# GpSimd's norm and sums between the groups, and the attention's products in the next group's second slot

## The chip, the cores and the metric

One core of one Trainium2 chip runs the whole program. The metric is the device time of one execution in microseconds; a kernel's figure is the median over several executions. A profile comes from one more execution of the same program and has a time of its own.

## The reference, cut to what matters

`x` and `ctx` hold 16 sequences of 128 tokens with 128 features. A block with cross-attention by correlation comes first, then an attention whose three inputs come out of tree-routed feed-forward layers:

```python
x = x + xattn(layernorm(x), ctx, ctx)       # correlation by FFT, the 9 best lags, softmax over them,
                                            # v rolled and weighted, @ Wo + bo
x = x + ffn(layernorm(x))

def ffn(x):
    q, k, v = fff(x, q_*), fff(x, k_*), fff(x, v_*)
    attn = softmax(einsum('bqd,bkd->bqk', q, k) / sqrt(128))
    return einsum('bqk,bkd->bqd', attn, v)

def fff(x, node_w, node_b, w1, b1, w2, b2): # a tree of depth 4 picks one of 16 leaves for each token
    sel = one_hot(leaf)
    hidden = relu(einsum('nd,ldh->lnh', x, w1) + b1) * sel     # 16 leaves of 64 units
    return einsum('lnh,lho->no', hidden, w2) + sel @ b2
```

## The kernel before, in words

The 16 sequences go in four groups of 4, so that a tile is 128 x 512. Everything is in SBUF; the five engines each run an instruction list written out by hand (`block.sync`, `gpsimd`, `tensor`, `scalar`, `vector`), and they meet only at semaphores. An engine works its list strictly in order, so where a call stands in a list decides what queues up behind it.

The bulk of a group is 24 steps: three trees (q, k, v) with eight pairs of leaves. `hidden_units` (lines 594 to 625) is one unit: three matmuls of 512 columns (fp32 split into a high and a low part) into one of two banks `hid_ps`, with a fourth matmul for the steps that have no mask. `leaf_outputs` (627 to 651) multiplies the result with the second layer, three matmuls that add up in `mlp_ps[tree % 2]`. TensorE runs four units ahead of the leaf outputs (`AHEAD`): at step s it does the unit of step s + 4 and then the leaf outputs of s; at the last two steps and behind the loop (698 to 739) it does the first four units of the next group j.

Between a unit and its leaf output stand, for masked steps: VectorE's `mask_units` (1103 to 1112; adds the bias, applies the mask, writes one of three buffers `gated`), ScalarE's `relu_hi` (817, the high part, `masked_hi`) and `relu_full` (827), and GpSimd's `subtract_high` (452 to 458, `masked_lo`, the low part). A unit needs the bank of the unit two before it, so it waits for that unit's `gated`; `mask_units` needs a buffer that GpSimd's subtraction of three steps before has freed. Steps without a mask (the first eight of group 0, the first four of the other groups) need no GpSimd: there VectorE's `split_masked` makes the low part (1114 to 1123). Masks are rows that GpSimd's `take_leaves` (424) packs, SP stores to DRAM and loads back spread out (346 to 363).

The other work is laid into the steps by the two tables `FIRST` (group 0) and `LATER` (42 to 49): for group j the second half of the first block (lag weights, their spectrum, `agg_product`, the output projection, `residual`, the second norm in Newton steps on VectorE at 964 to 972, the turn of the normed x (`turn_x2` on TensorE, `take_x2` on ScalarE, at `xturn`), the routing products (`route`, lines 580 to 587), the paths and `select_leaf`), and for group i = g + 2 its first half (spectra of x, q, correlation, best lags, exponentials).

GpSimd's list (460 to 473): the subtractions of each step; in group 0 also `add_output_bias(2)` ahead of step 9 (x + bo for group 2, read by `residual`), `norm_x(3)` ahead of step 16 (the first norm of group 3: six small instructions, 405 to 416, and four slices of 128 x 128, line 421) and `add_output_bias(3)` ahead of step 19; at the last step `take_leaves` for the next group.

The attention of group g: scores at step 18 or 20 into `turn[2]` (`attention_scores`, 673), VectorE's `softmax_max` (1125), ScalarE's `softmax_exps` (844, four exponentials with an accumulator read each), then `turn_probs` (681, four transposes into `turn[2]`) ahead of the leaf outputs of step 23, ScalarE's `take_probs` (850) at step 23; behind the loop `take_output(g, 2)` (833) copies v out of `mlp_ps[0]`, `turn_v` (653) turns it into `mlp_ps[0]`, `take_turned_v` (840) copies it out, and `attend(g)` (687) multiplies, the last thing on TensorE in a group. VectorE's `attention_out` (1131) adds the result to x, two sequences at the end of the group and two at step 0 of the next; SP then stores them. The last group has a tail of its own (`turn_last_v`, `attend_last`).

The core of TensorE's end of a group (730 to 734):

```python
                if j is not None:
                    hidden_units(j, AHEAD - 2)
                    turn_v(g)
                    hidden_units(j, AHEAD - 1)
                    attend(g)
```

Of the kernel before, what the change touches and what calls it, by code (L numbers as in the profile page):

```python
# [12 lines left out]
GROUPS = BATCH // G  # L13
# [6 lines left out]
PAIRS = LEAVES // 2  # L20
STEPS = TREES * PAIRS
# [19 lines left out]

FIRST = dict(ninth=0, ninth_off=1, weigh=2, lag_sum=3, turn=3, wspec=5, prod2=(6, 7), agg=9, scale=10, outproj=11,
             residual=12, mean1=13, rstd1=14, norm1=15, xturn=16, split=17, route=17, decide=18, path=19, select=20,
             x=7, q=9, prod=(10, 11), corr=13, top=16, less8=17, scores=20, smax=21, pturn=23,
             ninth2=19, ninth2_off=22, weigh2=23)
LATER = dict(lag_sum=2, turn=1, wspec=3, prod2=(4, 5), agg=7, scale=8, outproj=9,
             residual=10, mean1=11, rstd1=12, norm1=13, xturn=14, split=15, route=16, decide=17, path=18, select=19,
             x=5, q=7, prod=(8, 9), corr=11, top=14, less8=15, scores=18, smax=20, pturn=23,
             ninth2=18, ninth2_off=21, weigh2=22)
AHEAD = 4  # L50
BUFFERS = 6
# [91 lines left out]
def build(nc, x, ctx, consts, proj, bias3, bo, w1, w2, sel_rows, b1, node_w, node_b, out, leaf_rows):  # L143
    with ExitStack() as stack:
# [57 lines left out]
        prod = sb("prod", [P, G, D])  # L202
# [180 lines left out]
        def _(pool):  # L383
# [76 lines left out]
            norm_x(2)  # L460
            for g in range(GROUPS):
                for s in range(STEPS):
                    if g == 0:
                        if s == PAIRS + 1:
                            add_output_bias(2)
                        if s == 2 * PAIRS:
                            norm_x(3)
                        if s == 2 * PAIRS + 3:
                            add_output_bias(3)
                    if MASKED[g, s] is not None:  # L470
                        subtract_high(g, s)
                    if g + 1 < GROUPS and s == STEPS - 1:
                        take_leaves(g + 1)

        @block.tensor
        def _(pe):
# [150 lines left out]
            def leaf_outputs(g, s):  # L627
                tree, pair = divmod(s, PAIRS)
                buf = s % BUFFERS
                dst = mlp_ps[tree % 2]  # L630
                if pair == 0:
                    pe.wait_ge(w2_split, tree + 1)
                    pe.wait_ge(sel_w_done, TREES + 1)
                    if tree == 2:
                        pe.wait_ge(mlp_done, TREES * g + 1)
                    if g == 0 and tree < 2:

                        pe.wait_ge(k_done, GROUPS)
                        pe.wait_ge(v_done, GROUPS)
                    nc.tensor.matmul(dst[:], b2_w[:, tree], leaf_sel[g % 2][:], start=True, stop=False)  # L640
                pe.wait_ge(masked_hi_done, STEPS * g + s + 1)
                nc.tensor.matmul(dst[:], w2_hi[:, tree, pair], masked_hi[:, buf], start=False, stop=False)  # L642
                nc.tensor.matmul(dst[:], w2_lo[:, tree, pair], masked_hi[:, buf], start=False, stop=False)  # L643
                if MASKED[g, s] is None:
                    pe.wait_ge(masked_lo_done, plain_steps(g, s))
                else:
                    pe.wait_ge(gated_lo_done, MASKED[g, s])
                last = nc.tensor.matmul(dst[:], w2_hi[:, tree, pair], masked_lo[:, buf], start=False,  # L648
                                        stop=pair == PAIRS - 1)
                if pair == PAIRS - 1:  # L650
                    last.then_inc(mlp_ready, 1)
# [42 lines left out]
            def group(g):  # L694
                j = g + 1 if g + 1 < GROUPS else None
                i = g + 2 if g + 2 < GROUPS else None
                at = FIRST if g == 0 else LATER
                for s in range(STEPS):
                    if s + AHEAD < STEPS:
                        hidden_units(g, s + AHEAD)  # L700
                    if j is not None:
                        if s == at["turn"]:
                            turn_lag_weights(j)
                        if s == at["wspec"]:
                            lag_spectra(j)
                        if s == at["agg"]:
                            aggregate(j)
                        if s == at["outproj"]:
                            project_out(j)
                        if s == at["xturn"]:  # L710
                            turn_x2(j)
                        if s == at["route"]:
                            route(j)
                        if s == at["path"]:
                            follow_paths(j)
                    if i is not None:
                        if s == at["x"]:
                            x_spectra(i, turn[2])
                        if s == at["q"]:
                            project_x(i, q_bank(i))  # L720
                        if s == at["corr"]:
                            correlate(i)
                    if s == at["pturn"]:
                        turn_probs(g)
                    leaf_outputs(g, s)
                    if s == at["scores"]:
                        attention_scores(g)
                    if j is not None and s in (STEPS - AHEAD, STEPS - AHEAD + 1):
                        hidden_units(j, s + AHEAD - STEPS)
                if j is not None:  # L730
                    hidden_units(j, AHEAD - 2)
                    turn_v(g)
                    hidden_units(j, AHEAD - 1)
                    attend(g)
                else:
                    turn_last_v(0)
                    turn_last_v(1)
                    attend_last(0)
                    attend_last(1)
# [36 lines left out]
        def _(act):  # L776
# [77 lines left out]
            def group(g):  # L854
                j = g + 1 if g + 1 < GROUPS else None
                i = g + 2 if g + 2 < GROUPS else None
                at = FIRST if g == 0 else LATER
                for s in range(STEPS):
                    if g == 0 and s == 1:
                        lag_exps(1)  # L860
                    if s + AHEAD < STEPS:
                        relu_hi(g, s + AHEAD)
                    if j is not None and s in (STEPS - AHEAD, STEPS - AHEAD + 1):
                        relu_hi(j, s + AHEAD - STEPS)
                    if s == PAIRS:
                        take_output(g, 0)
                    if s == 2 * PAIRS:
                        take_output(g, 1)
                    if j is not None:
                        if s == at["turn"]:  # L870
                            take_lag_weights(j)
                        if s == at["xturn"]:
                            take_x2(j)
                    if i is not None:
                        if s == at["x"]:
                            take_x_spectra(i, turn[2])
                        if s == at["less8"] + 1:
                            lag_exps(i)
                    if s == at["smax"] + 1:
                        softmax_exps(g)  # L880
                    if s == at["pturn"]:
                        take_probs(g)
                    if s + AHEAD < STEPS:
                        relu_full(g, s + AHEAD)
                take_output(g, 2)
                if j is not None:
                    relu_hi(j, AHEAD - 2)
                    take_turned_v(g)
                    relu_hi(j, AHEAD - 1)
                else:  # L890
                    act.wait_ge(v_half_turned_ps[0], 1)
                    copy(v_sb[:, 0:2], by_seq(hid_ps[0])[:, 0:2]).then_inc(v_half_turned[0], 1)
# [58 lines left out]
        def _(dve):  # L951
# [201 lines left out]
            def group(g):  # L1153
# [3 lines left out]
                for s in range(STEPS):  # L1157
                    if g == 0:
                        if s == at["ninth"]:
                            found = ninth_lag(1)  # L1160
                        if s == at["ninth_off"]:
                            dropped = drop_ninth(found)
                        if s == at["weigh"]:
                            lag_weights(1, dropped)
                    elif s == 0:
                        attention_out(g - 1, (2, 3))
                    if j is not None:
                        if s == at["lag_sum"]:
# [46 lines left out]
                if j is not None:  # L1215
                    split_masked(j, AHEAD - 2)
                    split_masked(j, AHEAD - 1)
                    attention_out(g, (0, 1))
                else:
                    last_attention_out()  # L1220

# [88 lines left out]
```

## Time and profile before

| | us |
|---|---|
| median of 3 runs | 243.66 (242.01 to 243.98) |
| the profiled execution | 243.31 |
| span of its profile, first to last instruction | 241.5 |
| TensorE busy | 218.7 (91%) |
| VectorE busy | 156.6 (65%) |
| ScalarE busy | 143.0 (59%) |
| GpSimd busy | 137.4 (57%) |

The span is the time between the first and the last instruction on the core; the execution around it took 1.8 us more. PE is TensorE, PEld its weight loads, DVE VectorE, ACT ScalarE, POOL GpSimd, SP the queue that issues most DMAs. Line numbers in the trace (L457) are those of the kernel before; a line that several calls share, such as the copy at L778, is told apart by the tiles that it writes and reads, with buffer numbers left out (`w_raw` is also the name under which qT, kT, vT, v_sb, probs and probsT appear, as they lie in its space). Ends of matmuls are modelled.

### The profile page before, as it was taken

The numbers are of one execution on the slowest core, as the hardware profiler recorded it, in microseconds if no ns is written. First come the engines' busy times: TensorE is split into PE (matmuls) and PEld (weight loads), VectorE is DVE, ScalarE is ACT, GpSimd is POOL, SyncE is SP. The second block draws the span as 40 slices with busy tenths as digits, with TensorE's granted clock in tenths as the row PEclk, the third lists the DMA queues.
The fourth block names the chain that finished last, engine by engine and source line by source line (L and its number), as shares of the span: only waits on it lengthen the run. The fifth ranks groups of instructions, "written<-read, shape, count | busy, mean of one in ns | idle before, by whom it ended". The sixth has DMA issues, their size and how long they took to land.

```text
span 241.5 us, 3560 instructions
## 1 busy us (share of the span) xinstructions
PE 218.7 (91%) x1113; PEld 175.8 (73%) x1113; DVE 156.6 (65%) x406; ACT 143.0 (59%) x284; POOL 137.4 (57%) x131
## 2 busy tenths in 40 slices
PE   7779887999999769799999997999979979999983
PEld 6677775787888457587888675878857858888862
DVE  3639777796679554677589878467697626455522
ACT  3326653655825356656644596487447764888861
POOL 4390707587757975017735656066646830989860
PEclk9999999999999959999999999999999999999999
DMA  6998000038300000493110000853300019340001
GB/s 210 312 302 274 0 0 3 16 91 171 87 6 0 0 0 3 104 216 88 52 38 0 0 0 20 182 124 86 90 0 0 0 58 222 106 112 2 3 0 43
DMA packets 19171, 18.24 MB, mean 76 GB/s; under 512 B 1360, under 2 KB 18032, under 8 KB 19152
## 3 DMA queue, kind: packets, MB, share of 16 engines
q1 hardware_dynamic: 18960, 17.83, 29.3%
q10 hardware_dynamic: 192, 0.18, 0.3%
q8 instruction: 9, 0.15, 0.3%
q14 instruction: 10, 0.08, 0.1%
HBM read 16.56 MB, written 1.44 MB: 75 GB/s over the span
## 4 chain that ended last, share of the span: by engine, by line
PE 67%; DVE 15%; ACT 8%; issue 5%; POOL 3%; DVEq 0%; POOLq 0%
PE hid_ps L615 7%; PE hid_ps L616 7%; PE hid_ps L617 7%; PE mlp_ps L642 7%; PE mlp_ps L648 7%; PE mlp_ps L643 6%; DVE gated L1110 3%; ACT masked_hi L825 3%; PE turn_ps L536 2%; ACT w_raw L847 2%; PE turn_ps L537 2%; PE mlp_ps L481 2%; PE turn_ps L508 2%; PE hid_ps L624 2%; PE turn_ps L678 2%
## 5 line engine op out<-in xcount | busy, mean ns | idle before, releaser
L457 POOL TENSOR_TENSOR masked_lo<-gated,masked_hi 128x512 fp32r<-128x512 f32 x76 | 97.0, 1290 | 70.4 <-ACT gated L831 69.4
L825 ACT ACTIVATE masked_hi<-gated 128x512 fp32r<-128x512 f32 x76 | 47.9, 630 | 56.1 <-DVE gated L1110 55.9
L1110 DVE SCALAR_TENSOR_TENSOR gated<-hid_ps,b_col,w_raw 128x512 f32<-128x512 f32 x76 | 56.5, 748 | 33.5 <-PE hid_ps L617 30.0
L831 ACT ACTIVATE gated<-gated 128x512 f32<-128x512 f32 x76 | 47.0, 618 | 0.0
L615 PE MATMUL hid_ps<-x_hi,w_hi 128*128 128x512 f32 x96 | 39.6, 413 | 2.7 <-DVE gated L1110 2.2
L642 PE MATMUL mlp_ps<-masked_hi,w_hi 128*128 128x512 f32 x96 | 41.7, 434 | 0.0
L648 PE MATMUL mlp_ps<-masked_lo,w_hi 128*128 128x512 f32 x96 | 38.6, 402 | 0.8 <-POOL masked_lo L457 0.8
L643 PE MATMUL mlp_ps<-masked_hi,w_lo 128*128 128x512 f32 x96 | 38.3, 399 | 0.0
L616 PE MATMUL hid_ps<-x_lo,w_hi 128*128 128x512 f32 x96 | 38.2, 398 | 0.0
L617 PE MATMUL hid_ps<-x_hi,w_lo 128*128 128x512 f32 x96 | 38.1, 396 | 0.0
L1121 DVE SCALAR_TENSOR_TENSOR masked_lo<-hid_ps,masked_hi 128x512 fp32r<-128x512 f32 x20 | 13.8, 689 | 17.6 <-ACT masked_hi L825 17.3
L615 PEld LDWEIGHTS hid_ps<-x_hi,w_hi 128*128 128x128 f32 x96 | 18.3, 191 | 8.4 <-DVE gated L1110 3.9
L432 POOL TENSOR_TENSOR w_lo<-w_raw,w_hi 128x1024 fp32r<-128x1024 f32 x6 | 14.2, 2378 | 16.5 <-DVE sel_both L1236 7.2
L648 PEld LDWEIGHTS mlp_ps<-masked_lo,w_hi 128*128 128x128 f32 x96 | 18.3, 191 | 5.7 <-POOL masked_lo L457 1.2
L643 PEld LDWEIGHTS mlp_ps<-masked_hi,w_lo 128*128 128x128 f32 x96 | 18.4, 192 | 4.1 <-issue 0.7
L642 PEld LDWEIGHTS mlp_ps<-masked_hi,w_hi 128*128 128x128 f32 x96 | 18.4, 192 | 4.0 <-ACT masked_hi L825 0.7
L617 PEld LDWEIGHTS hid_ps<-x_hi,w_lo 128*128 128x128 f32 x96 | 18.2, 189 | 4.3
L616 PEld LDWEIGHTS hid_ps<-x_lo,w_hi 128*128 128x128 f32 x96 | 18.3, 190 | 3.8
L825 ACT ACTIVATE masked_hi<-hid_ps 128x512 fp32r<-128x512 f32 x20 | 11.9, 597 | 11.9 <-PE hid_ps L624 11.9
L536 PE MATMUL turn_ps<-table,prod 128*128 128x128 f32 x64 | 12.6, 278 | 1.7 <-DVE prod_swap L1017 1.7
L537 PE MATMUL turn_ps<-table,prod_swap 128*128 128x128 f32 x64 | 12.4, 275 | 0.0
L536 PEld LDWEIGHTS turn_ps<-table,prod 128*128 128x128 f32 x64 | 10.1, 191 | 2.6 <-DVE prod_swap L1017 2.0
(140 smaller groups left out, 323.7 us busy)
## 6 DMA issues: line engine op xcount, KB each, us to landing
w_raw<-leaf_rows_dram SPq DMA_DIRECT2D x38, 256.0 KB, 4.6
w_raw<-w_dram SPq DMA_DIRECT2D x6, 512.0 KB, 7.0
ctx_sb<-ctx_dram SPq DMA_DIRECT2D x4, 256.0 KB, 5.2
out_dram<-x_all SPq DMA_DIRECT2D x3, 256.0 KB, 4.3
x_all<-x_dram SPq DMA_DIRECT2D x2, 256.0 KB, 4.2
x_all<-x_dram SPq DMA_DIRECT2D x1, 512.0 KB, 8.8
sel_raw<-sel_rows_dram SPq DMA_DIRECT2D x1, 432.0 KB, 9.5
leaf_rows_dram<-sel_raw SPq DMA_DIRECT2D x4, 96.0 KB, 1.7
```

The costliest lines, as they stand in the source:

```text
L457: nc.gpsimd.tensor_tensor(masked_lo[:, s % BUFFERS], gated[n % GATED_BUFFERS][:], masked_hi[:, s % BUFFERS].bitcast(F32), ALU.subtract).th ...
L536: nc.tensor.matmul(by_seq(dst)[:, b], prod[:, b], cos, start=True, stop=False)
L537: last = nc.tensor.matmul(by_seq(dst)[:, b], prod_swap[:, b], odd, start=False, stop=True)
L615: nc.tensor.matmul(dst, w1_hi[:, tree, units], x_hi, start=True, stop=False)
L616: nc.tensor.matmul(dst, w1_hi[:, tree, units], x_lo, start=False, stop=False)
L617: last = nc.tensor.matmul(dst, w1_lo[:, tree, units], x_hi, start=False, stop=masked)
L642: nc.tensor.matmul(dst[:], w2_hi[:, tree, pair], masked_hi[:, buf], start=False, stop=False)
L643: nc.tensor.matmul(dst[:], w2_lo[:, tree, pair], masked_hi[:, buf], start=False, stop=False)
L648: last = nc.tensor.matmul(dst[:], w2_hi[:, tree, pair], masked_lo[:, buf], start=False, stop=pair == PAIRS - 1)
L825: nc.scalar.activation(masked_hi[:, s % BUFFERS], source, ACT.Relu).then_inc(masked_hi_done, 1)
L831: nc.scalar.activation(buf, buf, ACT.Relu).then_inc(gated_relu_done, 1)
L1110: nc.vector.scalar_tensor_tensor(gated[n % GATED_BUFFERS][:], hid_ps[s % 2][:], b1_col[:, s:s + 1], masks[load % MASK_BUFFERS][:, (n - 1) ...
```

## The change

GpSimd's `norm_x(3)` and the two `add_output_bias` leave the steps of group 0 and stand behind `take_leaves`, between groups. On TensorE `turn_probs(g)` moves from step 23 to the end of the group, behind the next group's fourth unit, where `attend(g)` stood, and `attend(g)` moves to step 1 of the next group; the last group keeps its order. As `attend` no longer stands ahead of the next group's first leaf output, that one gets a wait for `v_turned`, since it overwrites the bank from which ScalarE copies the turned v. ScalarE's `take_probs` and VectorE's `attention_out` move along, `sum_lags` goes from step 2 to step 0, and ScalarE's `take_output` stands behind `take_x2` where both fall on one step (step 16 of group 0). The two banks for hidden units stay two.

```diff
--- before.py
+++ after.py
@@ -41,11 +41,11 @@
 
 FIRST = dict(ninth=0, ninth_off=1, weigh=2, lag_sum=3, turn=3, wspec=5, prod2=(6, 7), agg=9, scale=10, outproj=11,
              residual=12, mean1=13, rstd1=14, norm1=15, xturn=16, split=17, route=17, decide=18, path=19, select=20,
-             x=7, q=9, prod=(10, 11), corr=13, top=16, less8=17, scores=20, smax=21, pturn=23,
+             x=7, q=9, prod=(10, 11), corr=13, top=16, less8=17, scores=20, smax=21,
              ninth2=19, ninth2_off=22, weigh2=23)
-LATER = dict(lag_sum=2, turn=1, wspec=3, prod2=(4, 5), agg=7, scale=8, outproj=9,
+LATER = dict(lag_sum=0, turn=1, wspec=3, prod2=(4, 5), agg=7, scale=8, outproj=9,
              residual=10, mean1=11, rstd1=12, norm1=13, xturn=14, split=15, route=16, decide=17, path=18, select=19,
-             x=5, q=7, prod=(8, 9), corr=11, top=14, less8=15, scores=18, smax=20, pturn=23,
+             x=5, q=7, prod=(8, 9), corr=11, top=14, less8=15, scores=18, smax=20,
              ninth2=18, ninth2_off=21, weigh2=22)
 AHEAD = 4
 BUFFERS = 6
@@ -460,17 +460,16 @@
             norm_x(2)
             for g in range(GROUPS):
                 for s in range(STEPS):
-                    if g == 0:
-                        if s == PAIRS + 1:
-                            add_output_bias(2)
-                        if s == 2 * PAIRS:
-                            norm_x(3)
-                        if s == 2 * PAIRS + 3:
-                            add_output_bias(3)
                     if MASKED[g, s] is not None:
                         subtract_high(g, s)
-                    if g + 1 < GROUPS and s == STEPS - 1:
-                        take_leaves(g + 1)
+                if g + 1 < GROUPS:
+                    take_leaves(g + 1)
+
+                if g == 0:
+                    norm_x(3)
+                    add_output_bias(2)
+                if g == 1:
+                    add_output_bias(3)
 
         @block.tensor
         def _(pe):
@@ -633,6 +632,9 @@
                     pe.wait_ge(sel_w_done, TREES + 1)
                     if tree == 2:
                         pe.wait_ge(mlp_done, TREES * g + 1)
+                    if g > 0 and tree == 0:
+
+                        pe.wait_ge(v_turned, g)
                     if g == 0 and tree < 2:
 
                         pe.wait_ge(k_done, GROUPS)
@@ -720,7 +722,9 @@
                             project_x(i, q_bank(i))
                         if s == at["corr"]:
                             correlate(i)
-                    if s == at["pturn"]:
+                    if g > 0 and s == 1:
+                        attend(g - 1)
+                    if g + 1 == GROUPS and s == STEPS - 1:
                         turn_probs(g)
                     leaf_outputs(g, s)
                     if s == at["scores"]:
@@ -731,7 +735,7 @@
                     hidden_units(j, AHEAD - 2)
                     turn_v(g)
                     hidden_units(j, AHEAD - 1)
-                    attend(g)
+                    turn_probs(g)
                 else:
                     turn_last_v(0)
                     turn_last_v(1)
@@ -862,15 +866,15 @@
                         relu_hi(g, s + AHEAD)
                     if j is not None and s in (STEPS - AHEAD, STEPS - AHEAD + 1):
                         relu_hi(j, s + AHEAD - STEPS)
-                    if s == PAIRS:
-                        take_output(g, 0)
-                    if s == 2 * PAIRS:
-                        take_output(g, 1)
                     if j is not None:
                         if s == at["turn"]:
                             take_lag_weights(j)
                         if s == at["xturn"]:
                             take_x2(j)
+                    if s == PAIRS:
+                        take_output(g, 0)
+                    if s == 2 * PAIRS:
+                        take_output(g, 1)
                     if i is not None:
                         if s == at["x"]:
                             take_x_spectra(i, turn[2])
@@ -878,7 +882,7 @@
                             lag_exps(i)
                     if s == at["smax"] + 1:
                         softmax_exps(g)
-                    if s == at["pturn"]:
+                    if g + 1 == GROUPS and s == STEPS - 1:
                         take_probs(g)
                     if s + AHEAD < STEPS:
                         relu_full(g, s + AHEAD)
@@ -887,6 +891,7 @@
                     relu_hi(j, AHEAD - 2)
                     take_turned_v(g)
                     relu_hi(j, AHEAD - 1)
+                    take_probs(g)
                 else:
                     act.wait_ge(v_half_turned_ps[0], 1)
                     copy(v_sb[:, 0:2], by_seq(hid_ps[0])[:, 0:2]).then_inc(v_half_turned[0], 1)
@@ -1162,7 +1167,9 @@
                             dropped = drop_ninth(found)
                         if s == at["weigh"]:
                             lag_weights(1, dropped)
-                    elif s == 0:
+                    elif s == 2:
+                        attention_out(g - 1, (0, 1))
+                    elif s == 3:
                         attention_out(g - 1, (2, 3))
                     if j is not None:
                         if s == at["lag_sum"]:
@@ -1215,7 +1222,6 @@
                 if j is not None:
                     split_masked(j, AHEAD - 2)
                     split_masked(j, AHEAD - 1)
-                    attention_out(g, (0, 1))
                 else:
                     last_attention_out()
 
```

## Rows read from the trace of the kernel before

**Rows 1.** The page: TensorE's busy share, and its granted clock in 40 slices.
```profile
PE 218.7 (91%) x1113; PEld 175.8 (73%) x1113; DVE 156.6 (65%) x406; ACT 143.0 (59%) x284; POOL 137.4 (57%) x131
...
PEclk9999999999999959999999999999999999999999
```

**Rows 2.** Timeline of PE: start, duration, instruction, [idle before <- releaser].
```profile
79.47 0.39 PE L615 MATMUL hid_ps<-x_hi,w_hi 128*128 128x512 f32 x1
...
82.24 0.50 PE L648 MATMUL mlp_ps<-masked_lo,w_hi 128*128 128x512 f32 x1 [0.77 <-POOL masked_lo L457]
83.21 0.50 PE L615 MATMUL hid_ps<-x_hi,w_hi 128*128 128x512 f32 x1 [0.47 <-DVE gated L1110]
...
86.38 0.76 PE L584 MATMUL turn_ps<-x_hi,node_hi 128*128 128x512 f32 x1 [2.21 <-ACT x_hi L778]
...
97.69 0.39 PE L643 MATMUL mlp_ps<-masked_hi,w_lo 128*128 128x512 f32 x1
97.92 0.40 PE L648 MATMUL mlp_ps<-masked_lo,w_hi 128*128 128x512 f32 x1
99.73 0.66 PE L684 MATMUL turn_ps<-table,w_raw 128*128 128x128 f32 x4 [1.42 <-ACT w_raw L847]
...
150.43 0.66 PE L684 MATMUL turn_ps<-table,w_raw 128*128 128x128 f32 x4 [1.38 <-ACT w_raw L847]
```

**Rows 3.** Timeline of POOL in group 0, around norm_x(3).
```profile
73.59 1.29 POOL L457 TENSOR_TENSOR masked_lo<-gated,masked_hi 128x512 fp32r<-128x512 f32 x1 [0.92 <-ACT gated L831]
...
77.67 3.29 POOL L421 TENSOR_SCALAR x_norm<-x_all,mean_var,rstd 128x128 f32<-128x128 f32 x4
80.92 3.74 POOL L457 TENSOR_TENSOR masked_lo<-gated,masked_hi 128x512 fp32r<-128x512 f32 x3
84.62 1.27 POOL L398 TENSOR_TENSOR x_bo<-x_all,bo_all 128x512 f32<-128x512 f32 x1
```

**Rows 4.** Windows: length, busy us (x instructions) by engine, granted clock, DMA.
```profile
12.00:18.00 6.00, 4.51 (x36) 4.27 (x37) 2.12 (x4) 1.79 (x4) 5.56 (x10) 1.00 1.09 300
...
84.00:86.40 2.40, 0.19 (x2) 0.05 (x1) 0.73 (x2) 2.10 (x5) 2.40 (x3) 0.68 0.00 0
86.40:91.80 5.40, 5.40 (x13) 4.19 (x14) 4.15 (x13) 1.92 (x4) 3.23 (x3) 0.51 0.00 0
```

**Rows 5.** Timelines of DVE (group 0, then group 2) and of POOL (group 2).
```profile
75.80 0.75 DVE L1110 SCALAR_TENSOR_TENSOR gated<-hid_ps,b_col,w_raw 128x512 f32<-128x512 f32 x1
...
176.50 0.75 DVE L1110 SCALAR_TENSOR_TENSOR gated<-hid_ps,b_col,w_raw 128x512 f32<-128x512 f32 x1
...
178.46 0.16 DVE L968 SCALAR_TENSOR_TENSOR newton<-newton,var_eps 128x4 f32<-128x4 f32 x1
178.66 1.21 DVE L971 SCALAR_TENSOR_TENSOR rstd<-newton,rstd 128x4 f32<-128x4 f32 x1
179.80 0.74 DVE L1110 SCALAR_TENSOR_TENSOR gated<-hid_ps,b_col,w_raw 128x512 f32<-128x512 f32 x1
...
178.58 1.27 POOL L457 TENSOR_TENSOR masked_lo<-gated,masked_hi 128x512 fp32r<-128x512 f32 x1 [0.77 <-ACT gated L831]
```

**Rows 6.** Timelines of DVE and of PE in group 1, around its routing and scores.
```profile
131.51 0.74 DVE L1110 SCALAR_TENSOR_TENSOR gated<-hid_ps,b_col,w_raw 128x512 f32<-128x512 f32 x1
...
134.65 0.73 DVE L1110 SCALAR_TENSOR_TENSOR gated<-hid_ps,b_col,w_raw 128x512 f32<-128x512 f32 x1
...
136.67 0.47 PE L584 MATMUL turn_ps<-x_hi,node_hi 128*128 128x512 f32 x1 [0.18 <-ACT x_hi L778]
...
142.57 1.13 PE L678 MATMUL turn_ps<-w_raw 128*128 128x128 f32 x8 [0.24 <-ACT lag_exp L806]
```

**Rows 7.** Timelines of ACT and of POOL at the first boundary.
```profile
99.47 0.21 ACT L847 ACTIVATION_READ_ACCUMULATOR w_raw<-turn_ps,s_bias 128x1 f32 x1
...
101.13 0.60 ACT L778 ACTIVATE w_raw<-mlp_ps 128x512 f32<-128x512 f32 x1
...
107.98 1.29 POOL L457 TENSOR_TENSOR masked_lo<-gated,masked_hi 128x512 fp32r<-128x512 f32 x1 [10.97 <-ACT gated L831]
```

## The prediction, made before the changed kernel was run

> **What bounds the kernel now.** I read the page's busy shares and its row of granted clocks first: TensorE is busy 91% of the span, so what a change gives must show as TensorE idle less, or as TensorE clocked higher, and the clock is below full in one slice only [rows 1]. Then I read TensorE's timeline for instructions with idle time ahead of them. From 54 us on there are two kinds of them that this change can touch [rows 2]: three waits in a row in the first group (0.77, 0.47 and 2.21 us, at 82.24, 83.21 and 86.38), and one wait of 1.42 us at the first group boundary (99.73), repeated with 1.38 at 150.43 and once more, also 1.38, at 197.28. The idle figure is counted from a modelled end 0.39 us (0.50 after a restart) behind the start, while in a full stream one matmul starts 0.23 behind the one before (97.69 and 97.92) [rows 2], so start to start each wait loses 0.16 us more (0.27 the one behind a restart): 0.93 + 0.74 + 2.37 = 4.0 us in group 0, and 1.58 + 1.54 + 1.54 = 4.7 at the boundaries.
>
> Next, GpSimd's timeline ahead of the three waits [rows 3]. Its subtraction for step 15 ends at 74.88, and the next starts at 80.92: in between stands norm_x(3), some 6 us, 3.29 of them the four slices of L421. The subtractions for steps 16 to 18 are late by that much, VectorE's gated waits for a buffer that they free, and TensorE waits for all of them; the next wait is for x_hi, which ScalarE makes behind the late work. Then the windows [rows 4]: behind these waits the granted clock drops to 0.51 for the 5.40 us from 86.4, in which 13 matmuls run that take 13 x 0.23 = 3.0 at full clock. That is another 2.4 us. So norm_x(3) at step 16 costs 4.0 + 2.4 = 6.4 us.
>
> **Part 1: norm_x(3) and the two sums x + bo go behind take_leaves.** What goes: the 6.4 us above. What stays hidden: at the first boundary GpSimd idles 10.97 us before the first subtraction of group 1, at 107.98 [rows 7]. Norm (6.0) and one sum (1.27, as the one at 84.62) [rows 3] need 7.3 us; if the boundary becomes about 1.1 us shorter, 2.6 us are to spare. The consumers (the spectra of x at step 5, the residual at step 10) come later still. The sum for group 3 alone stands in the next gap. None of this issues a DMA, and take_leaves keeps its place ahead of it, so the stores and loads of masks are not moved. I cost this at 0; without the cover it would cost what it overruns, one for one. Removing the sum at step 9 gains nothing, as TensorE has no wait there.
>
> What is late next in group 0? Group 2 runs the same steps without a norm on GpSimd, so it is the model. VectorE's gated at 75.80 corresponds to that at 176.50, an offset of 100.70 [rows 5]. In group 2 one of the small Newton instructions lasts 1.21 us, where the one ahead of it takes 0.16; it starts 0.08 behind a subtraction on GpSimd (178.58, 1.27 long) and ends with it [rows 5]. In group 0 nothing held them, as GpSimd was in the norm; once the subtractions are back on time I expect group 2's course, hold included, and gated for step 18 at 179.80 - 100.70 = 79.10, ending about 79.85. The hidden units of step 20, which started at 79.47 [rows 2], need that bank: 79.89, a loss of 0.4. From that gated to the second one behind it group 1 takes 131.51 to 134.65 = 3.14 us, and from there to the start of the routing products 136.67 - 134.65 = 2.02 [rows 6]. So routing can start at 79.10 + 3.14 + 2.02 = 84.26. TensorE reaches it 2.8 us behind 79.89 (ten matmuls at 0.23 and four transposes), at 82.7: a wait of 1.6. In this group routing stands only one step behind the turn of x2, in the later groups two, so its wait is longer than their 0.18 [rows 6]. Last, the scores wait for the exponentials as in group 1 (0.24, start to start 0.40) [rows 6]. New losses 0.4 + 1.6 + 0.4 = 2.4. Net of part 1: 6.4 - 2.4 = 4.0 us.
>
> Here the Trainium skill bears on it (SBUF — State Buffer, section Who interferes with whom): a VectorE instruction with two SBUF inputs and a GpSimd instruction that reads SBUF exclude each other for a whole instruction. The trace agrees for the Newton instruction (1.21 us beside GpSimd's 1.27). By that rule the norm's slices, moved to the boundary, can hold up lag_w, which has two SBUF inputs; an estimate from that is one slice of 0.8 us, of which some 0.4 would reach TensorE through the masked_lo behind it, so 236.6 in place of the forecast.
>
> **Part 2: take_x2 ahead of take_output on ScalarE.** It matters only in group 0, where both stand at step 16. It takes one copy of 0.5 to 0.6 us (as that at 101.13) [rows 7] out of the way of routing; the 2.02 above, from a group without that copy, already holds it. The copy comes later, but its reader, the scores, is four steps off.
>
> **Part 3: the turn of the probabilities behind the next group's fourth unit, the attention's products in slot 1.** What goes: the three waits at L684, 4.7 us. They were there because the exponentials finish long after leaf_outputs of step 22; the last accumulator read ends at 99.68 [rows 7]. What is late next: turn_v waits for take_output(g, 2), which stands behind those exponentials on ScalarE. TensorE, no longer held, does leaf_outputs of step 23 (three matmuls) and the third unit (four) right behind 97.92: 97.92 + 8 x 0.23 = 99.8. The copy can start at about 99.6 and takes 0.60 [rows 7], so turn_v starts at 100.25: a new wait of 0.45. Then the fourth unit covers the copy of v, the turned probabilities were finished 2 us before, and the copy of them (ScalarE, behind relu_hi of the fourth unit) has a unit, a leaf output, another unit and four transposes, some 2.5 us, before attend asks for it. The new wait for v_turned, ahead of leaf_outputs of step 0, has turn_probs and a unit in front of it (1.1 us) against a relu_hi and a copy of 0.6 each that start while the fourth unit still runs: 0. If it were not covered, it would hold everything behind leaf_outputs on TensorE, at most 0.6 per boundary. On VectorE attention_out now stands in slots 2 and 3 and sum_lags in slot 0: the wait for attend_ps is ahead of gated for steps 6 and 7, but attend ends before the units of step 6 do, so nothing queues up. On SP the stores of the output go out a few us later, between loads of masks that wait for VectorE anyway. Net of part 3: 4.7 - 3 x 0.45 = 3.3 us. Bounds: 0 (the wait only moves) to 4.7.
>
> **Sum.** 4.0 + 3.3 = 7.3 us. The profiled execution took 243.31 (span 241.5); 243.31 - 7.3 = 236.0. 243.31 lies 0.35 below the median of the runs (243.66), so I put the time at 236.2, between the two bases.
>
> **Rivals.** (a) *The hold between VectorE and GpSimd doesn't come back in group 0.* Against it: group 2's steps are the same. Then gated of step 18 is as before 1.5 us sooner, routing waits some 0.5 and step 20 nothing, 1.5 us more are gained: 234.7. (b) *The clock falls again at routing.* For it: 1.6 us idle with 0.4 us shortly before and after, in the place where it fell before; it fell inside the last wait (a mean of 0.68 over the 2.40 us from 84.0) [rows 4]. Against it: 1.42 us idle at 99.73 did not lower it, and between 12 and 18 us, with TensorE busy 4.51 of 6.00, it was 1.00 [rows 4]. Price 2.4: 238.6. (c) *The boundary wait only moves*, from L684 to turn_v or v_turned, because ScalarE's queue is the limit there. For it: the exponentials are a queue of 1.4 us in front of everything. Against it: eight matmuls and one unit now lie beside it. Gain of part 3 nought: 239.5. (d) *Slower: GpSimd's norm overruns its gap at the first boundary*, so that the masked_lo of group 1 start late and TensorE waits for them. It costs what they take beyond the 2.6 us of slack, one for one, and decides once norm and sum are 2.6 + 7.3 = 9.9 us longer, 17 us in place of 7.3. Against it: the four slices take 3.29 us beside a busy VectorE [rows 3]. At that point the time is 243.3, beyond it more.
>
> **How the numbers follow.** Forecast 0.58, (a) 0.16, (b) 0.11, (c) 0.11, (d) 0.04. A measurement of this kernel tells about 1%, 2.4 us. Forecast, (a), (b) and most of (c) lie under 241.2: faster 0.91, same 0.05 ((c) together with a lower clock, (d) in part), slower 0.04. The range goes from 233.8 (a little below (a), with part 3 at its upper bound) to 239.0, which takes in (b).
>
> **What would show it.** No GpSimd L421 inside group 0's steps 16 to 19; no slice of granted clock below 9 tenths; in group 0 one wait of over 1 us, ahead of L584, and a long Newton instruction beside L457; at the three boundaries no idle ahead of L684, some 0.3 to 0.5 us ahead of L656; L457's idle at the first boundary shrunk from 10.97 to 2 to 4 us. Wrong: a low clock in group 0, a wait of over 1 us ahead of L656 or of L640, or L648 waiting for GpSimd early in group 1.

## The result, and the profile after

The changed kernel takes 235.67 us (median of 4 runs, 234.94 to 236.04), the kernel before 243.64 beside it: a ratio of 0.9701, with a 95% interval of 0.967 to 0.9732. The forecast was 236.2, with 233.8 to 239.0 as its range. The profiled execution went from 243.31 to 235.95, 7.4 us less where the sum said 7.3. One run of a kernel shown below, the one with the slices done twice, took 359.49 us at a mean granted clock of 0.562 and is left out of its figures.

The page after answers to [rows 1]: TensorE's busy share, and its granted clock in 40 slices.

```profile
PE 216.5 (92%) x1109; PEld 174.6 (75%) x1113; DVE 157.9 (67%) x406; ACT 142.2 (61%) x284; POOL 138.1 (59%) x131
...
PEclk9999999999999999999999999999999999999999
```

The slice at half clock is gone. TensorE's timeline of the kernel after, with the instructions of group 0 and of the boundaries that had to wait; it answers to [rows 2]. The load at the start ran 0.34 us later in this execution (the first wait behind it stands at 48.16 in place of 47.82), so 0.34 is to be taken off when times are compared with those of before.

```profile
80.24 0.50 PE L614 MATMUL hid_ps<-x_hi,w_hi 128*128 128x512 f32 x1 [0.27 <-DVE gated L1115]
...
84.62 0.47 PE L583 MATMUL turn_ps<-x_hi,node_hi 128*128 128x512 f32 x1 [1.34 <-ACT x_hi L782]
...
90.32 1.13 PE L680 MATMUL turn_ps<-w_raw 128*128 128x128 f32 x8
...
96.61 0.66 PE L658 MATMUL mlp_ps<-table,w_raw 128*128 128x128 f32 x4 [0.28 <-ACT w_raw L782]
...
146.06 0.66 PE L658 MATMUL mlp_ps<-table,w_raw 128*128 128x128 f32 x4 [0.24 <-ACT w_raw L782]
...
191.65 0.66 PE L658 MATMUL mlp_ps<-table,w_raw 128*128 128x128 f32 x4 [0.24 <-ACT w_raw L782]
```

The unit of step 20 starts at 80.24, which is 79.90 on the old time axis (worked out: 79.89); routing at 84.62, that is 84.28 (worked out: 84.26). The waits ahead of L684 [rows 2] have gone, and at each boundary a short one ahead of `turn_v` (L658 here) has come: 0.28, 0.24 and 0.24 us idle, 0.44 to 0.40 start to start.

What [rows 5] foretold for group 0 stands in the timelines of VectorE and GpSimd after:

```profile
78.08 0.16 DVE L973 SCALAR_TENSOR_TENSOR newton<-newton,var_eps 128x4 f32<-128x4 f32 x1
78.28 1.25 DVE L976 SCALAR_TENSOR_TENSOR rstd<-newton,rstd 128x4 f32<-128x4 f32 x1
79.45 0.74 DVE L1115 SCALAR_TENSOR_TENSOR gated<-hid_ps,b_col,w_raw 128x512 f32<-128x512 f32 x1
...
78.22 1.29 POOL L457 TENSOR_TENSOR masked_lo<-gated,masked_hi 128x512 fp32r<-128x512 f32 x1 [0.78 <-ACT gated L835]
```

The small Newton instruction now lasts 1.25 us: it starts 0.06 behind GpSimd's subtraction and ends with it, and gated of step 18 comes at 79.45 (79.11 on the old axis; worked out: 79.10).

GpSimd's timeline after, at the first boundary; it answers to [rows 7] and [rows 3]:

```profile
93.32 0.61 POOL L428 CAST sel_raw<-leaf_sel 96x512 bf16<-96x512 f32 x1
...
96.67 3.55 POOL L421 TENSOR_SCALAR x_norm<-x_all,mean_var,rstd 128x128 f32<-128x128 f32 x4
100.19 1.28 POOL L398 TENSOR_TENSOR x_bo<-x_all,bo_all 128x512 f32<-128x512 f32 x1
102.77 1.30 POOL L457 TENSOR_TENSOR masked_lo<-gated,masked_hi 128x512 fp32r<-128x512 f32 x1 [1.30 <-ACT gated L835]
```

Norm and sum stand in what was a gap of 10.97 us [rows 7]; 1.30 of it are left, where the prediction had 2.6 to spare and 2 to 4 as its sign. The gap is 8.84 us long here (93.93 to 102.77), so it became 2.1 shorter where 1.1 was reckoned, and norm and sum took 7.5 in place of 7.3. TensorE has no wait for GpSimd behind it.

Where the 7.4 us came from, by landmarks of TensorE's timeline. From the first wait behind the load to the scores of group 0: 94.00 - 47.82 = 46.18 before, 90.32 - 48.16 = 42.16 after: 4.0 us. The rest, 241.5 - 94.0 = 147.5 before and 234.1 - 90.3 = 143.8 after: 3.7 us, the three boundaries. The load gave 0.3 back.

### The profile page after: what moved, and what is told of

The parts are those of the page before. It is cut to its first block, busy times and chain, and to the rows that moved or that the text cites. A ratio compares the mean times of both kernels' runs of the same rounds, so it can differ in the third digit from the quotient of the medians.

```text
span 234.1 us, 3556 instructions
## 1 busy us (share of the span) xinstructions
PE 216.5 (92%) x1109; PEld 174.6 (75%) x1113; DVE 157.9 (67%) x406; ACT 142.2 (61%) x284; POOL 138.1 (59%) x131
## 4 chain that ended last, share of the span: by engine, by line
PE 66%; DVE 18%; ACT 8%; issue 5%; DVEq 1%; POOL 0%; another core or an unknown queue 0%; POOLq 0%
PE hid_ps L614 7%; PE hid_ps L615 7%; PE hid_ps L616 7%; PE mlp_ps L644 6%; PE mlp_ps L650 6%; PE mlp_ps L645 6%; DVE gated L1115 4%; PE turn_ps L535 3%; ACT w_raw L851 2%; ACT masked_hi L829 2%; PE turn_ps L536 2%; PE mlp_ps L480 2%; PE turn_ps L507 2%; PE turn_ps L680 2%; PE hid_ps L623 2%
## 5 line engine op out<-in xcount | busy, mean ns | idle before, releaser
L644 PE MATMUL mlp_ps<-masked_hi,w_hi 128*128 128x512 f32 x96 | 41.0, 427 | 0.0
L650 PE MATMUL mlp_ps<-masked_lo,w_hi 128*128 128x512 f32 x96 | 38.0, 395 | 0.0
```

## The experiments

All times are medians; the ratio is to the kernel before, run beside it on the same chip. The changed kernel's own ratio was 0.9701 at first and 0.9734 beside the last kernels, so a difference of 0.3% between two ratios that were not measured side by side says nothing by itself.

**GpSimd's norm alone back in group 0.** The changed kernel, with

```diff
 for s in range(STEPS):
+    if g == 0 and s == 2 * PAIRS:
+        norm_x(3)
     if MASKED[g, s] is not None:
         subtract_high(g, s)
 ...
 if g == 0:
-    norm_x(3)
     add_output_bias(2)
```

> The changed kernel with norm_x(3) ahead of step 16 of group 0 again, all else as changed. My theory (the norm there delays three subtractions, and the waits behind them lower TensorE's clock): waits ahead of the leaf output of step 16, the unit of step 21 and the routing come back, clock near 0.5 for some 5 us, 4.0 us slower than the changed kernel, 239.7. Rival 1 (the gain came from the boundaries, the norm was hidden): 235.7 to 236.5. Rival 2 (only the waits return, not the low clock): 237.3.

Measured: 238.61 us, ratio 0.9831 (0.9792 to 0.987), 1.3% or some 3.2 us slower than the changed kernel by the ratios. TensorE's timeline in group 0, and windows from 84 us (length, busy time by engine, granted clock, DMA):

```profile
82.38 0.50 PE L651 MATMUL mlp_ps<-masked_lo,w_hi 128*128 128x512 f32 x1 [0.78 <-POOL masked_lo L457]
83.34 0.50 PE L615 MATMUL hid_ps<-x_hi,w_hi 128*128 128x512 f32 x1 [0.46 <-DVE gated L1116]
86.03 0.76 PE L584 MATMUL turn_ps<-x_hi,node_hi 128*128 128x512 f32 x1 [1.73 <-ACT x_hi L783]
```

```profile
84.00:86.00 2.00, 0.30 (x2) 0.00 (x0) 0.82 (x3) 1.70 (x4) 2.00 (x2) 0.80 0.00 0
86.00:87.00 1.00, 0.97 (x2) 0.79 (x3) 1.00 (x5) 0.90 (x2) 0.03 (x1) 0.50 0.00 0
87.00:90.00 3.00, 3.00 (x8) 2.31 (x7) 1.99 (x7) 1.15 (x2) 1.62 (x2) 0.50 0.00 0
```

The three waits and the low clock are back, so the norm in the steps is their cause. The price is 0.8 us below what I expected, and the runs say why: two at a mean clock of 0.986 took 239.3 and 239.5, two at 0.993 took 237.8 and 237.9. So, by the mean clocks, the time for which the clock stays low differs from run to run, and with it 1.6 us. The waits themselves were traced in one of the four runs only; the last of them is 1.73 and not 2.21 [rows 2], as the new order of ScalarE's copies stayed.

**GpSimd's part alone.** The kernel before, with the new order of GpSimd's list and nothing else.

> The kernel before with GpSimd's part of the change alone (norm and sums between the groups). My theory: 3.5 to 4.0 us faster than before, 239.6 to 240.1; the three waits of 1.4 us ahead of L684 stay, the clock stays at 1.00; routing waits 0.5 us longer than in the changed kernel, as take_output stands ahead of take_x2. Rival (the parts don't add up, for example because GpSimd's norm now meets the old boundary's work): less than 2.5 us faster, above 241.

Measured: 241.12 us, ratio 0.9907 (0.9875 to 0.994). TensorE's timeline, then two windows:

```profile
85.25 0.48 PE L583 MATMUL turn_ps<-x_hi,node_hi 128*128 128x512 f32 x1 [1.83 <-ACT x_hi L777]
97.98 0.66 PE L683 MATMUL turn_ps<-table,w_raw 128*128 128x128 f32 x4 [1.47 <-ACT w_raw L846]
```

```profile
83.00:86.00 3.00, 1.17 (x5) 0.42 (x3) 1.33 (x4) 2.33 (x5) 1.50 (x2) 0.99 0.00 0
86.00:87.00 1.00, 1.00 (x3) 0.82 (x4) 1.00 (x8) 0.00 (x0) 1.00 (x1) 0.50 0.00 0
```

My theory held for the waits and missed for the clock: I had said that it stays at 1.00. In three runs it did (mean 0.999 to 1.000), and they took 239.3 to 239.7, about as expected; in five the mean was 0.992, and they took 241.1 to 241.6. The profile is of one of the five: the clock fell behind routing's wait of 1.83 us. So the median misses the range that I gave and meets the figures of the rival (above 241), but not its reason: the waits ahead of L683 are 1.47, 1.38 and 1.38, much as before. This is rival (b) of the prediction, at work in a kernel that has neither part 2 nor part 3.

**ScalarE's order undone.** The changed kernel, with `take_output` ahead of `take_x2` at step 16 again:

```diff
+if s == PAIRS:
+    take_output(g, 0)
+if s == 2 * PAIRS:
+    take_output(g, 1)
 if j is not None:
     if s == at["turn"]:
         take_lag_weights(j)
     if s == at["xturn"]:
         take_x2(j)
-if s == PAIRS:
-    take_output(g, 0)
-if s == 2 * PAIRS:
-    take_output(g, 1)
```

> The changed kernel with ScalarE's take_output ahead of take_x2 again. My theory: routing in group 0 waits one copy longer, 1.8 to 1.9 us idle in place of 1.34, and the kernel is up to 0.5 us slower (235.7 to 236.2), less where the scores' wait behind it absorbs it. Rival (TensorE's wait is set by VectorE's x_lo, not by the copy to x_hi): no change in the wait ahead of the first routing product.

Measured: 236.71 us, ratio 0.9749 (0.9713 to 0.9786). The wait is 1.83 us in place of 1.34, as expected, since the copy of x_hi starts at 84.37 behind the other one. ScalarE's and TensorE's timelines, then a window:

```profile
83.89 0.58 ACT L782 ACTIVATE w_raw<-mlp_ps 128x512 f32<-128x512 f32 x1
84.37 0.59 ACT L782 ACTIVATE x_hi<-turn_ps 128x512 fp32r<-128x512 f32 x1
...
85.10 0.47 PE L583 MATMUL turn_ps<-x_hi,node_hi 128*128 128x512 f32 x1 [1.83 <-ACT x_hi L782]
```

```profile
86.00:87.00 1.00, 1.00 (x3) 0.81 (x4) 1.00 (x6) 0.00 (x0) 0.90 (x1) 0.50 0.00 0
```

Three runs at a mean clock of 1.000 took 235.5 to 236.0, within the changed kernel's own spread: the 0.5 us of the copy alone can hardly be measured. Three at 0.992 to 0.993 took 237.5 to 237.6, so that the median lies above the range that I gave. What the order of the two copies is worth is mostly the clock: in the two kernels whose profiles show 1.83 us of wait it fell, by the mean clocks, in 8 of 14 runs; in the changed kernel, with 1.34 us, in none of 8. There the mean was 0.996 or more in each, and in the one at 0.996 that was profiled it is low only behind TensorE's last matmul (0.61 from 232 to 234 us).

**The two sums back at steps 9 and 19.** The changed kernel, with the norm between the groups and the sums where they were.

> The changed kernel with the two sums x + bo back at steps 9 and 19 of group 0, the norm between the groups. My theory: no change (within 0.3 us of 235.7), since GpSimd idles there: 2 us before the subtraction of step 19. Rival (each sum of 1.27 us holds up subtractions as the norm did, or holds VectorE's instructions with two SBUF inputs): 0.5 to 1.3 us slower, with a wait ahead of a leaf output behind step 9 or step 19.

Measured: 235.18 us, ratio 0.9697 (0.9667 to 0.9726): no difference from the changed kernel's 0.9701. The sums were hidden; within the intervals, all of GpSimd's part is the norm.

**Is it GpSimd's reading that holds VectorE?** The changed kernel, with two of GpSimd's subtractions replaced:

```diff
 def subtract_high(g, s):
     ...
+    if g == 0 and s in (2 * PAIRS, 2 * PAIRS + 1):
+        nc.gpsimd.memset(masked_lo[:, s % BUFFERS].bitcast(F32), 0.0).then_inc(gated_lo_done, 1)
+        return
```

> The changed kernel with GpSimd's subtractions of steps 16 and 17 of group 0 replaced by a fill of masked_lo with zeros, which reads nothing (the low part of these two units is left out). My theory (the long Newton instructions on VectorE, 0.65 and 1.25 us, are held by GpSimd's reads): both become 0.16, gated of step 18 comes 1.5 us sooner, the unit of step 20 doesn't wait, routing waits some 0.5 us less 1.0, and the kernel is 1.0 to 1.9 us faster than the changed one, about 234. Rival 1 (their length has another cause): both stay long, no change. Rival 2 (the gain is taken back by the scores' wait for the exponentials): Newton short, kernel within 0.4 us of 235.5.

Measured: 233.66 us, ratio 0.963 (0.9582 to 0.9678). Timelines of VectorE, GpSimd and TensorE:

```profile
77.17 0.16 DVE L979 SCALAR_TENSOR_TENSOR rstd<-newton,rstd 128x4 f32<-128x4 f32 x1
...
77.59 0.53 POOL L458 MEMSET masked_lo<- 128x512 f32 x1 [1.54 <-ACT gated L838]
...
82.54 0.47 PE L586 MATMUL turn_ps<-x_hi,node_hi 128*128 128x512 f32 x1 [0.41 <-ACT x_hi L785]
```

The kernel leaves out the low part of these two units. The Newton instructions are short, gated of step 18 follows them 1.5 us sooner, the unit of step 20 has no wait any more, and routing waits 0.41 in place of 1.34. Counted from the first wait behind the load, the scores of group 0 start 1.5 us sooner (88.25 - 47.55 = 40.70 in place of 42.16). A fill is also shorter than a subtraction (0.53 for 1.29) and here does not fall on the same instants, so the run shows that the subtractions cause the hold, not by which port. The Trainium skill says by which (SBUF — State Buffer, Who interferes with whom): an instruction of VectorE with two SBUF inputs contends with a GpSimd instruction that reads SBUF, not with one that only writes. No run here shows that by itself.

**How much room has GpSimd at the boundary?** The changed kernel, with the four slices of `norm_x(3)` done twice, and four times (the same values each time).

> The changed kernel with the four slices of norm_x(3) done twice at the first boundary (3.3 us more on GpSimd). My theory: GpSimd was free 1.30 us before the first subtraction of group 1 came up, and that subtraction's result is asked for 3.3 us after it is done, so an overrun of 2.0 us costs nothing on TensorE: 235.2 to 235.7, no wait ahead of a leaf output. Rival (no slack beyond the idle time): 2.0 us slower, 237.5.

> The same with the slices done four times (10 us more on GpSimd). My theory: the overrun is 8.7 us and the slack behind it 3 to 4, so TensorE waits for the masked_lo of step 4 of group 1 and the kernel is 4 to 6 us slower, 240 to 241.5, with L650 or its like waiting for GpSimd at the first leaf output of group 1 that has a mask; if that long wait lowers the clock, 1.7 to 3.4 more. Rival (later work absorbs it): under 2 us slower.

Measured, side by side: twice 235.28 us (three runs), ratio 0.9695 (0.964 to 0.975), four times 242.58, ratio 0.9994 (0.9966 to 1.0023). Twice: GpSimd's first five subtractions then run without a gap, and TensorE waits for none of them:

```profile
103.90 6.29 POOL L462 TENSOR_TENSOR masked_lo<-gated,masked_hi 128x512 fp32r<-128x512 f32 x5
```

Four times, GpSimd's and TensorE's timelines and windows:

```profile
96.40 9.99 POOL L422 TENSOR_SCALAR x_norm<-x_all,mean_var,rstd 128x128 f32<-128x128 f32 x12
106.49 3.12 POOL L426 TENSOR_SCALAR x_norm<-x_all,mean_var,rstd 128x128 f32<-128x128 f32 x4
...
112.11 0.56 PE L655 MATMUL mlp_ps<-masked_lo,w_hi 128*128 128x512 f32 x1 [4.54 <-POOL masked_lo L462]
113.06 0.79 PE L619 MATMUL hid_ps<-x_hi,w_hi 128*128 128x512 f32 x1 [0.39 <-DVE gated L1120]
```

```profile
108.00:112.00 4.00, 0.00 (x0) 0.00 (x0) 0.00 (x0) 0.00 (x0) 4.00 (x5) 1.00 0.00 0
112.00:116.00 4.00, 3.49 (x13) 2.83 (x13) 3.65 (x6) 2.30 (x4) 4.00 (x5) 0.57 0.38 86
```

The slices took 13.2 us (96.40 to 109.61) in place of 3.55, so 9.7 more on GpSimd cost TensorE a wait of 4.54 + 0.16 = 4.7, and the room was 5.0 us. The changed kernel's own timelines give 4.9: 1.30 idle ahead of the first subtraction, and from its end at 104.07 another 3.6 until the leaf output that reads its result:

```profile
107.68 0.39 PE L650 MATMUL mlp_ps<-masked_lo,w_hi 128*128 128x512 f32 x1
```

Beyond that room it cost one for one, and more: about 0.5 for the wait of 0.39 behind it, and the clock at 0.57 for 4 us (1.7 us): 4.7 + 0.5 + 1.7 = 6.9 of the 7.1 measured. The mean clock was 0.984 to 0.993 in all ten runs.

**The turn of v behind the next group's fourth unit.** The changed kernel, with

```diff
 hidden_units(j, AHEAD - 2)
-turn_v(g)
 hidden_units(j, AHEAD - 1)
+turn_v(g)
 turn_probs(g)
 ...
 relu_hi(j, AHEAD - 2)
-take_turned_v(g)
 relu_hi(j, AHEAD - 1)
+take_turned_v(g)
 take_probs(g)
```

> The changed kernel with turn_v behind the next group's fourth unit, ahead of turn_probs, and take_turned_v behind that unit's relu_hi. My theory (turn_v waits 0.44 us, start to start, for the copy behind the exponentials, and a unit is cover enough): the three waits ahead of the turn go, no wait at the leaf output of step 0 for v_turned comes in their place, 1.3 us faster than the changed kernel, 233.9 to 234.4. Rival (the wait moves on to the leaf output of step 0, which needs the copied v): 235.2 to 235.7 with 0.3 to 0.5 us idle ahead of the matmul with b_w at each boundary.

Measured: 234.48 us, ratio 0.9657 (0.9616 to 0.9698), 0.4% below the changed kernel by the ratios, 1.0 us of the 1.3. From the first wait behind the load to the end of the span it is 184.8 us (233.0 - 48.24) where the changed kernel has 185.9, 1.2 less. TensorE's timeline at the first boundary has no idle time, neither ahead of the turn nor of the leaf output of step 0:

```profile
97.19 0.60 PE L658 MATMUL mlp_ps<-table,w_raw 128*128 128x128 f32 x4
...
98.75 0.40 PE L642 MATMUL mlp_ps<-leaf_sel,b_w 128*128 128x512 f32 x1
```

The intervals overlap, so the timelines carry this verdict more than the times.

**Towards a faster kernel.** On top of that, first VectorE's `drop_eight` ahead of `split_x2`:

```diff
+if i is not None and s == at["less8"]:
+    drop_eight(i)
 if j is not None:
     if s == at["split"]:
         split_x2(j)
 ...
-        if s == at["less8"]:
-            drop_eight(i)
```

> The kernel with turn_v later, and on VectorE drop_eight ahead of split_x2, where VectorE idles 1.18 us for x_hi. My theory (the chain from there through gated of steps 21 and 22 to the exponentials and the scores sets group 0 and the same steps of group 1): scores come 0.4 us sooner in group 0 and the waits of 0.29 and 0.24 in group 1 go; 0.5 to 1.3 us faster than the kernel with turn_v later. Rival (x_hi and the routing set these steps, VectorE's order is hidden): within 0.3 us of it.

and then, in addition, routing one step later in group 0 and the lags' exponentials one step sooner on ScalarE:

```diff
-FIRST = dict(... xturn=16, split=17, route=17, ...)
+FIRST = dict(... xturn=16, split=17, route=18, ...)
 ...
-if s == at["less8"] + 1:
+if s == at["less8"]:
     lag_exps(i)
```

> The one with drop_eight first, and in group 0 routing one step later (behind the unit of step 22), and ScalarE's exponentials of the lags one step sooner, ahead of the relu that waits for VectorE. My theory (routing's wait of 1.34 us is time in which TensorE could do a leaf output and a unit, and the scores' wait behind it goes with the earlier exponentials): no wait over 0.5 us in group 0, about 1.5 us faster than the one before, 232 to 233. Rival (routing later makes decide and the paths late, and the wait moves to the paths or to the unit of step 23): within 0.4 us of the one before, with a new wait of about 1 us ahead of L591 or a unit.

> The changed kernel once more, on the chip of these runs: 234.9 to 236.0, clock 0.996 or more in each run.

Measured, side by side: 232.83 us, ratio 0.96 (0.958 to 0.9621); 231.2 us, ratio 0.9543 (0.952 to 0.9566); the changed kernel 235.95, ratio 0.9734 (0.9714 to 0.9754). By the timelines both steps did what was expected: from the first wait behind the load to the end of the span they take 183.5 and 181.9 us where the kernel with the turn later has 184.8, the waits of 0.29 and 0.24 in group 1 are gone with the first, and with the second none over 0.27 is left in group 0. The last kernel is 2.0% faster than the changed one and 4.6% faster than the one before. TensorE's timeline of it, in group 0:

```profile
83.42 0.39 PE L614 MATMUL hid_ps<-x_hi,w_hi 128*128 128x512 f32 x1
84.22 0.47 PE L583 MATMUL turn_ps<-x_hi,node_hi 128*128 128x512 f32 x1
```

Routing starts 36.46 us behind the first wait after the load, as in the changed kernel, but a leaf output and a unit now stand where TensorE waited.

## Why the prediction was right, and where it was not

*What the norm cost, and what comes instead (part 1).* Right in mechanism and, for the profiled execution, in size: 4.0 us worked out, 4.0 by the landmarks. The norm put back alone brings back all three waits and the low clock. Moved alone, without the new order of ScalarE's copies, it takes the first wait away and shortens the others (0.27 and 1.83 are left), but keeps the clock up in three of eight runs only; so the 4.0 belong to both changes together, as the sum had them. Reading group 0's future from group 2 carried the numbers: gated of step 18, the unit of step 20 and routing came within 0.02 us of the times worked out. The hold of 1.25 us on VectorE, which the trace of before did not have in group 0, was part of that, so rival (a) fell; the replaced subtractions show this hold and a shorter one of 0.65 to be worth 1.5 us by TensorE's timeline and 1.7 by the ratios, whose intervals just touch.

*The low clock.* The term of 2.4 us was that of one execution. In the 15 runs of the kernel before that stood beside the first four experiments the mean clock was 0.986 in ten and 0.992 to 0.993 in five, and the five took 241.85 to 242.17 where the ten took 242.63 to 244.19. The term varies by more than 1 us from run to run. That the sum met the measured time so closely is therefore in part luck: both the profile and three of the four runs of the kernel before had taken 243 us or more. Beside the last kernels, where six of eleven runs of it were at 0.992 to 0.993, its median was 242.12, and the gain 6.2 us.

*Part 2.* The wait was right, the worth was not. I gave the order of the two copies no gain of its own, as the 2.02 us from group 1 already held it; its effect on the clock stood nowhere. The undone order costs 0.5 us of wait, but also lets the clock fall in about half the runs, 1.6 us each time, 1.0 at the median. Rival (b) was held against the forecast's own wait of 1.6 us, where it did not come true; it does, in about half the runs, at a wait 0.5 us longer.

*Part 3.* Right: 3.3 us worked out, 3.7 by the landmarks; the new wait ahead of `turn_v` is 0.40 to 0.44 us where 0.45 was worked out. Part 3 was not taken back alone; the run without it and without part 2 still has the waits of 1.47, 1.38 and 1.38. Rival (c), the wait that only moves, fell.

*GpSimd at the boundary.* The work is hidden, as said. The room was mis-sized twice: I counted 2.6 us, the idle time alone, and 1.30 of that were there; and the whole room is 4.9 to 5.0, since the first subtraction's result is needed only 3.6 us after it is done. I put break-even at 9.9 us more; the run with 9.7 more is indeed even with the kernel before, but by luck, through other terms: more room, and then the clock. Why the gap became 2.1 us shorter and not 1.1 stays open.

*The alternative by the Trainium skill's rule* (SBUF — State Buffer, Who interferes with whom), that the norm's slices would hold up lag_w, did not come at the first boundary. Timelines of VectorE at the first boundary, then of VectorE and GpSimd at the second:

```profile
96.51 0.69 DVE L1059 SCALAR_TENSOR_TENSOR lag_w<-corr_less,lag_exp 128x512 f32<-128x512 f32 x1
...
144.78 0.86 DVE L1059 SCALAR_TENSOR_TENSOR lag_w<-corr_less,lag_exp 128x512 f32<-128x512 f32 x1
...
143.78 1.30 POOL L398 TENSOR_TENSOR x_bo<-x_all,bo_all 128x512 f32<-128x512 f32 x1
```

VectorE was first there, by 0.16 us, and lag_w took its 0.69; the four slices took 3.55 where the repeated ones in the run with twice the slices took 3.12. That GpSimd, which has room there, did the waiting fits the rule and was not tested by itself. At the second boundary a small hold did come: the sum for group 3 was on GpSimd first, and lag_w, which starts in its last 0.3 us, took 0.86. With the sums back in their steps all four lag_w take 0.68 to 0.69. TensorE waits for none of this.

## What to carry to other kernels

A wait of one engine is worth more than its length when it is long enough to lower TensorE's clock: look at the granted clock behind each wait, and at several runs, as here it fell in about half of them. When a helper's work is taken out of a stage, a stage of the same kernel that never had it shows what is late next, here to 0.02 us. And the room for work put in a gap reaches to the point where the next result is asked for (4.9 us here), not only to the next instruction (1.30).

## What the runs showed of the hardware that was not expected

The clock is not a function of the program alone: in the two kernels profiled with a wait of 1.83 us ahead of routing the mean clock was 0.992 to 0.993 in 8 of 14 runs and 0.999 to 1.000 in the others. In the two profiles, both of runs where it fell, from 86 to 87 us the granted clock was 0.50, the lower of the two levels, though TensorE was busy again.

GpSimd's fill of a 128x512 tile took 0.53 us, where a subtraction of that size took 1.29.

Since the boundary is shorter, VectorE waits there for the masks. Its timeline in the changed kernel, at the first boundary:

```profile
100.69 1.41 DVE L1115 SCALAR_TENSOR_TENSOR gated<-hid_ps,b_col,w_raw 128x512 f32<-128x512 f32 x2 [0.32 <-DMA w_raw<-leaf_rows_dram]
```

The chart of waits has 2.8 us of it in three places, 1.25 the longest, where the kernel before had none. It reaches TensorE nowhere yet; whether it bounds a still shorter boundary was not tested.
